# On-chip buffers of a three-layer graph network laid out anew

### Which function is being tuned?

```python
h = relu(layernorm(x))
for l in range(3):
    si = h @ attn_w[l, :d];  sj = h @ attn_w[l, d:]
    scores = leaky_relu(si[:, :, None] + sj[:, None, :] + attn_b[l], 0.2)
    scores = where(adj + eye > 0, scores, -inf)
    agg = softmax(scores) @ h
    y = layernorm(h + agg) * g1[l] + beta1[l]
    ff = gelu(y @ W1[l] + b1[l]) @ W2[l] + b2[l]
    h = layernorm(y + ff) * g2[l] + beta2[l]
out = x + h
```

### What was edited?

The program, its instructions and their order stay. What changes is the order in which the buffers are allocated, and with it their addresses within a partition. A filler of 1,920 bytes comes first, then the large buffers, then the small ones (12 to 512 bytes a partition). Before, `sij` (512 bytes) stood between `masked` and the weights, and `ab`, `b1c`, `g1c`, `be1c`, `ident`, `ssc`, `negm`, `den` and `rden` stood between other large ones; the large buffers themselves are multiples of 2048 bytes a partition, but for `junk` (1024 bytes), which is the last of them.

```diff
+        sb("align", [P, 480])
         xs = sb("xs", [P, ITEMS, GPI, D])
         masked = sb("masked", [P, ITEMS, GPI, P], U8)
-        sij = sb("sij", [P, ITEMS, 2 * GPI])
         W1hi = sb("W1hi", [P, KD, HID], F32R)
         W1lo = sb("W1lo", [P, KD, HID], F32R)
         W2hi = sb("W2hi", [P, KH, D], F32R)
         W2lo = sb("W2lo", [P, KH, D], F32R)
         W1raw = sb("W1raw", [P, KD, HID])
         W2raw = sb("W2raw", [P, KH, D])
-        ab = sb("ab", [P, L])
         rows = sb("rows", [P, 2, 7, D])
-        b1c = sb("b1c", [P, L, KH])
-        g1c = sb("g1c", [P, L, KD])
-        be1c = sb("be1c", [P, L, KD])
-        ident = sb("ident", [P, P])
 
         xin = sb("xin", [P, GPI, D])
         adjin = sb("adjin", [P, GPI, P], I32)
-        ssc = sb("ssc", [P, 2, GPI])
         t = sb("t", [P, P, GPI])
         e = sb("e", [P, GPI, P])
         eT = sb("eT", [P, GPI, P])
-        negm = sb("negm", [P, GPI])
-        den = sb("den", [P, GPI])
-        rden = sb("rden", [P, GPI])
         r = sb("r", [P, GPI, D])
...
         junk = sb("junk", [P, 2, D], BF16)
+        sij = sb("sij", [P, ITEMS, 2 * GPI])
+        ab = sb("ab", [P, L])
+        b1c = sb("b1c", [P, L, KH])
+        g1c = sb("g1c", [P, L, KD])
+        be1c = sb("be1c", [P, L, KD])
+        ident = sb("ident", [P, P])
+        ssc = sb("ssc", [P, 2, GPI])
+        negm = sb("negm", [P, GPI])
+        den = sb("den", [P, GPI])
+        rden = sb("rden", [P, GPI])
         st0 = sb("st0", [P, GPI, 6])
```

### What does the profiler show before the change?

How to read it: one execution, slowest core, us unless ns; L and a number is a source line. 1 busy time by engine, 2 the same in 40 slices (tenths; PEclk the granted TensorE clock), 3 DMA queues, 4 the chain that set the end, 5 groups by cost and what they waited for, 6 DMA issues and landing times.

```text
span 1273.4 us, 26883 instructions
## 1 busy us (share of the span) xinstructions
PE 1235.3 (97%) x7940; PEld 1117.2 (88%) x7940; DVE 1153.7 (91%) x2988; ACT 1061.3 (83%) x1938; POOL 573.9 (45%) x536
## 2 busy tenths in 40 slices
PE   4789999999999999999999999999999999999997
PEld 3678898888899989999999999998999999999996
DVE  7899999999999899989998999899989998998766
ACT  5689899898988898888888888888888888888853
POOL 1334445444544444445344434443555555455543
PEclk9899999999999999999999999999999999999999
DMA  7112111111200004000000000000111121112112
GB/s 205 60 42 59 35 34 41 58 33 33 92 9 9 10 18 121 9 8 17 8 8 8 17 8 9 15 12 10 43 49 42 43 72 50 41 55 61 42 34 83
DMA packets 58187, 51.05 MB, mean 40 GB/s; under 512 B 13456, under 2 KB 51216, under 8 KB 58128
## 3 DMA queue, kind: packets, MB, share of 16 engines
q1 hardware_dynamic: 44880, 38.17, 10.0%
q10 hardware_dynamic: 13248, 12.16, 3.5%
HBM read 41.83 MB, written 8.48 MB: 40 GB/s over the span
## 4 chain that ended last, share of the span: by engine, by line
PE 73%; DVE 11%; issue 9%; POOL 3%; ACT 2%; DVEq 1%; DMA 0%; ACTq 0%; POOLq 0%
PE F L1038 32%; PE U L1013 32%; PE T L988 5%; PE T L997 3%; DVE junk L594 1%; DVE Glo L710 1%; PE T L981 1%; DVE st L606 1%; DVE xs L757 1%; POOL Hlo L372 1%; POOL rs L354 1%; DVE xs L749 1%; DVE st L699 1%; POOL Glo L377 1%; DVE r L692 1%
## 5 line engine op out<-in xcount | busy, mean ns | idle before, releaser
L1038 PE MATMUL F<-W2hi,Ghi 128*128 128x256 f32 x1536 | 443.6, 289 | 5.8 <-DVE Glo L710 5.8
L1038 PE MATMUL F<-W2lo,Ghi 128*128 128x256 f32 x1536 | 429.5, 280 | 0.0
L1038 PE MATMUL F<-W2hi,Glo 128*128 128x256 f32 x1536 | 429.1, 279 | 0.0
L501 ACT ACTIVATE G<-U,b1c 128x512 f32<-128x512 f32 x384 | 264.5, 689 | 156.3 <-PE U L1013 152.5
L377 POOL TENSOR_TENSOR Glo<-G,Ghi 128x512 fp32r<-128x512 f32 x96 | 134.9, 1405 | 417.6 <-ACT Ghi L503 417.6
L1038 PEld LDWEIGHTS F<-W2hi,Ghi 128*128 128x128 f32 x1536 | 290.3, 189 | 22.3 <-issue 8.7
L1038 PEld LDWEIGHTS F<-W2lo,Ghi 128*128 128x128 f32 x1536 | 290.4, 189 | 12.9
L1038 PEld LDWEIGHTS F<-W2hi,Glo 128*128 128x128 f32 x1536 | 290.1, 189 | 0.0
L710 DVE TENSOR_TENSOR Glo<-G,Ghi 128x512 fp32r<-128x512 f32 x288 | 199.4, 693 | 85.1 <-ACT Ghi L503 84.8
L503 ACT ACTIVATE Ghi<-U,b1c 128x512 fp32r<-128x512 f32 x384 | 263.6, 686 | 0.0
L1013 PE MATMUL U<-Hhi,W1hi 128*128 128x512 f32 x768 | 244.7, 400 | 2.6 <-ACT Hhi L522 2.6
(11 more groups left out here) (86 smaller groups left out, 1811.0 us busy)
## 6 DMA issues: line engine op xcount, KB each, us to landing
t<-sj_dram ACTq DMA_DIRECT2D x45, 256.0 KB, 3.2
xs<-in_x_dram SPq DMA_DIRECT2D x16, 512.0 KB, 4.3
xin<-in_x_dram SPq DMA_DIRECT2D x15, 512.0 KB, 3.8
out_dram<-xs SPq DMA_DIRECT2D x15, 512.0 KB, 4.6
adjin<-in_adj_dram SPq DMA_DIRECT2D x16, 256.0 KB, 2.8
W1raw<-in_L_gnn_W_dram SPq DMA_DIRECT2D x3, 1024.0 KB, 9.6
W2raw<-in_L_gnn_W_dram SPq DMA_DIRECT2D x3, 1024.0 KB, 12.0
rows<-in_L_gnn_attn_w_dram SPq DMA_DIRECT2D x3, 256.0 KB, 6.5
```

The lines of the kernel that those rows point to most:

```text
L501: nc.scalar.activation(G[:, c % 2, :], U[:, c % 2, :], ACT.Gelu, bias=b1c[:, l, c:c + 1]).then_inc(gelu_done, 1)
L1038: last = nc.tensor.matmul(F[:, p, b, d0:d0 + D], g[:, toks], w[:, c, :], start=(c == 0 and q % PER == 0 and at_ == 0), stop=(c == KH - 1 a ...
```

### What were the times without the change?

| | |
|---|---|
| median of 3 runs | 1276.13 us (1275.97 to 1277.53) |
| profiled execution: its time / its span | 1275.52 us / 1273.4 us |
| granted TensorE clock, mean | 0.991 |
| TensorE matmul busy | 1235.3 us (97%) |
| TensorE weight loads busy (beside the matmuls) | 1117.2 us (88%) |
| VectorE busy | 1153.7 us (91%) |
| ScalarE busy | 1061.3 us (83%) |
| GpSimd busy | 573.9 us (45%) |
| DMA | 51.05 MB, mean 40 GB/s |

### Did it help?

New time over old: 1.0097, so slower.

The kernel became slower: 1288.8 us median (1287.97 to 1289.07, 4 runs) against 1276.52 us (1275.97 to 1277.53, 4 runs) of the kernel before. The ratio is 1.0097, 95% interval 1.0084 to 1.0110, so the loss of about 12.3 us is well clear of the noise.

The account below looks back on a forecast made before the run. The prediction took TensorE to bound the kernel; 0 us in the steady part and 0 to -0.5 us at the start gave 1275.9 us, with a range of 1255 to 1281 us.

Parts of the forecast that it names:

- TensorE bounds the kernel and is never idle in the steady part: From 900 to 1100 us TensorE is busy for all 200 us at full granted clock, other engines and DMA queues below it.
- The first 50 us: Start of the kernel: the only sizeable TensorE idle time, 23.75 us, where other engines' gains could give 0 to -0.5 us.
- The addresses can matter only by how fast an engine reads or writes an operand from where it starts: Whole path: no instruction is added or removed, so only an operand's start changing an engine's read or write speed could matter.
- Neighbours do not set the pace of the stream: Twelve W2 matmuls take 1.39 us in the steady part and 1.41 us at the end, where other engines have little left.
- The stream's cost does not hang on the address: W1 and W2 matmuls cost nearly the same per column at different operand offsets, so 0 us change in the steady part.
- The mean of 116 ns over twelve matmuls: W2 in the steady part: twelve matmuls in 1.39 us, 116 ns each, taken as the cost of the stream.
- The way to end slower: Large buffers at one offset collide when engines read together; 4608 W2 matmuls at 120 ns, 18 us, 1294 us; chance slower 0.15.
- The way to end faster: Operand start sets the pace; 3% off 4608 W2 and 2304 W1 matmuls, 32 us, 1244 us; chance faster 0.27.
- The range of 1255 to 1281 us: Whole kernel: the range given around the forecast of 1275.9 us, with chance 0.58 of a time within 0.2%.

### Why was the prediction wrong?

The measured outcome has one main cause: the place of the feed-forward operands Hhi, Hlo, Ghi and Glo against the weights. Before, they lay 832 bytes, an odd multiple of 64, from where the weights lie (both counted modulo 2048); in the new layout both start on the same multiple of 2048. A usual chunk of twelve W2 matmuls, which read one of each, then takes 1433 ns instead of 1386 and settles at 120.0 ns a matmul instead of 113.3. A gap of 64 bytes put ahead of Hhi, in an otherwise unchanged new layout, brought the kernel from 1288.8 to 1273.6 us; a gap of 128 bytes between the weights and all that follows left it at 1288.5. Not shown is whether the distance of the two operands counts or the own place of Hhi, Hlo, Ghi and Glo modulo 128 bytes: the weights lay on a multiple of 128 in every kernel.

- *TensorE bounds the kernel and is never idle in the steady part.* Right. Because of it the loss shows in full: busy time grew by 13.6 us and the span by 13.1. The first 50 us are not quite the only idle time, as they hold 23.75 of the 38.1 us, but nothing of the outcome hangs on that.
- *The addresses can matter only by how fast an engine reads or writes an operand from where it starts.* Right as to the path: no wait is new, and TensorE's own matmuls became slower. It thought of each operand by itself, and did not ask how two operands of one matmul lie to each other.
- *Neighbours do not set the pace of the stream.* Right as far as VectorE and ScalarE go. The kernel after has 1.43 us for twelve W2 matmuls both in the steady part and at the end of the span, where these two are idle. The Trainium skill says the same on its page "SBUF — State Buffer", section "Who interferes with whom": when engines read and write SBUF at the same time TensorE does not wait for another engine, and its reads of the moving operand and of the weights have a port each. These traces agree with the first, by the same 1.43 us. On the second they do not decide. With the feed-forward operands 0 or 128 bytes off the weights a step takes 25.6 us, and 64 or 832 bytes off 25.2; that may be one read in the way of the other, or the place of one operand by itself.
- *The stream's cost does not hang on the address, since W1 and W2 cost nearly the same per column although their operands start at different offsets.* This is the step that failed. Both products read one operand from the weights' offset (640 bytes past a multiple of 2048) and one from the other (1472); only the roles of moving and stationary operand are exchanged. So both had the same distance, 832 bytes, and the comparison could show the effect neither of a distance nor of a place. What the runs showed in its place: with that distance made 0 a usual chunk of W2 went from 1386 to 1433 ns, a step from 25.26 to 25.59 us and the kernel from 1276.5 to 1288.8 us. The distance was there to be worked out: the diff takes out the nine small buffers, 832 bytes with their rounding, that stood between the weights and the operands they meet.
- *The mean of 116 ns over twelve matmuls.* It hid the sign. The single intervals ran at 117 to 123 ns and then at 113.3, for equal work, and at the end of the span twelve took 1.41 us, 117.5 ns each. A stream with several paces for equal matmuls depends on something else than its columns.
- *The way to end slower: large buffers at the same offset collide, 120 instead of 116 ns on each of 4608 W2 matmuls, 18 us, 1294 us.* It was stated as the strongest rival and given a chance of only 0.15. Its pace of 120 ns is what was measured. Its price was somewhat too high, since a usual chunk of twelve went from 1386 to 1433 ns, 3.9 ns a matmul, while two chunks of each step, those behind the transposes of `e` and behind the aggregation, lose only 4 and 18 ns; over the 48 steps W2's loss comes to about 14 us. Its mechanism was near but not right: it spoke of engines that collide, and the loss is within TensorE, since it stays where VectorE and ScalarE are idle. That its pace of 120 ns came out to the digit is luck, as no row gave that number.
- *The way to end faster: the start of an operand sets the pace.* Moving every buffer by 640 bytes left the step at 25.587 us, so a start that all buffers share makes no difference whether it is 0 or 640 bytes past a multiple of 2048; the start modulo 128 was not tested by itself, as 640 is a multiple of 128. That a layout can be faster than before is true (1273.1 us with a gap of 64 bytes between the weights and all that follows), but by about 3 us and not by 32.
- *The range of 1255 to 1281 us* leaned the wrong way. It gave 21 us to a gain that no row supported and 5 to a loss whose price had just been worked out as 18.

The Trainium skill's page "TensorE: Matmul & The Clock Gate", section "Back-to-back issue gap", says that the spacing of matmuls in a stream is set by the matmul and its weight load together. These traces fit: moving Ghi and Glo alone, which are what is loaded as W2's weights, took W2's chunk of twelve from 1433 to 1413 ns.

What stays open: why odd and even multiples of 64 bytes differ, and whether they count for the distance or for the place. Only the distances 0, 64, 128 and 832 were run, and what the memory does inside was not seen. It also stays open why moving the operands of only one product helps by half (Ghi and Glo alone, 1280.1 us) or harms (Hhi and Hlo alone, 1294.1 us), and why the layout of before, with an odd distance, has a step 0.09 us longer than the best ones; its chunks of W1 take 1398 and 1408 ns in the first and the last chunk of a step, where a gap of 64 bytes behind the weights gives 1374 and 1399, and its last W2 matmuls pass at 117.5 ns, where with gaps of 64 or 832 bytes behind the weights they pass at 113.3. So the layout of before was itself not the best for its own distance.

### What carries over to other kernels?

Where TensorE is busy all the time, where buffers lie is part of the tuning. For a stream of fp32r matmuls like this one it is worth trying a filler of 64 bytes between the weights and the other operands, rather than having both on the same round address, and for all products that alternate at once: moving one product's operands alone cost 5 us in one case. With the weights on a multiple of 128 bytes, such a filler was worth 15 us of 1289 here. Look at the intervals between the starts of equal matmuls, not at the busy share: 100% busy was the same at 113 and at 120 ns, and several paces for equal work are a sign that the layout counts.

### What did the runs show of the hardware?

- Matmuls of 256 columns of fp32r, each with its weight load, settle at one of a few paces: 113.3, 117.5 or 120.0 ns. At the granted clock of 1.00 (2.4 GHz) that is 272, 282 and 288 cycles. The first two both occur in the kernel before, with one and the same pair distance. With the operands behind the weights moved by 128 bytes the intervals do not settle, but go round between 112 and 128 ns.
- The fp32 aggregation did not feel the layout: its eight matmuls take 1.73 us in the middle of the chains of before, after and all seven kernels with a gap or a longer filler.
- VectorE's low part of gelu (L711) took 775 ns in the mean in the kernel after instead of 693, with some up to 1.8 us; why was not looked into. It was off the path: TensorE's wait for it was 5.0 us against 5.8 before.

The group of the kernel after that answers to this: busy us, mean ns of one, idle before, releaser.

```profile
L711 DVE TENSOR_TENSOR Glo<-G,Ghi 128x512 fp32r<-128x512 f32 x288 | 223.1, 775 | 90.1 <-ACT Ghi L504 89.2
...
L1039 PE MATMUL F<-W2hi,Ghi 128*128 128x256 f32 x1536 | 446.7, 291 | 5.0 <-DVE Glo L711 5.0
```
